# An audio tower with a mixture of experts on one core: expert tiles of 512, 256 and 128 slots in place of 512 and 256

## What was changed

The stage now has 20 tiles of 512 slots, 8 of 256 and 7 of 128. After five tiles of 512, a tile of 512 and a small one alternate to the end: 512, 256, 512, 256, then 128 and 256 by turns, and the last is of 128. The table arithmetic counts remainders in quarters (67 steps in place of 45, not shown) and its first reach test starts lower. In a tile of 128, four up chunks fill one PSUM bank side by side and ScalarE applies four relus of 128 columns into one row of 512. VectorE casts and subtracts that row at once, two rows in a tile. The down chunks 0 to 3 come after all eight up chunks, 4 to 7 after the first up chunk of the next tile. Before its relus, a tile of 128 has the first two weight pieces and the x of the next tile split, then two more pieces; the next tile splits its other four itself behind its first chunk, and its bookkeeping (marks) moves from the end of the tile before to its own second chunk.

```diff
@@ -54,18 +54,20 @@
 PAIR_TOK = 2 * T
 E, FF = 8, 1024
 FC = FF // P
-TS, TH = 512, 256
-R, RH = TS // P, TH // P
-NB, NH = 2 * NTOK // TS, 7
-SIZES = [R, R, R] + [R, R, R, RH] * NH
+TS, TH, TQ = 512, 256, 128
+R, RH, RQ = TS // P, TH // P, TQ // P
+NB, NH, NQ = 20, 8, 7
+SMALL = [RH, RH] + [RQ, RH] * (NQ - 1) + [RQ]
+SIZES = [R] * (NB - len(SMALL)) + [r for s in SMALL for r in (R, s)]
 MAXT = NTOK // TS
 REG = NTOK + TS
-NT = NB + NH
+NT = NB + NH + NQ
 NC = NT
-assert [SIZES.count(r) for r in (R, RH)] == [NB, NH]
+assert [SIZES.count(r) for r in (R, RH, RQ)] == [NB, NH, NQ] and NB * R + NH * RH + NQ * RQ == 2 * NTOK // P + E - 1
...
             def running_number():
@@ -1266,7 +1269,7 @@
     def __init__(self, n):
         self.n, self.s, self.i = n, n % 2, (n + 1) % 4
         self.r = SIZES[n] if self.exists() else R
-        self.col = {R: 0, RH: NB}[self.r] + SIZES[:max(n, 0)].count(self.r)
+        self.col = {R: 0, RH: NB, RQ: NB + NH}[self.r] + SIZES[:max(n, 0)].count(self.r)
...
         return self.n
@@ -1291,7 +1294,7 @@
 
     def ahead(self):
 
-        return {R: FC, RH: 6}[self.prev().r]
+        return {R: FC, RH: 6, RQ: 4}[self.prev().r]
 
     def own(self):
 
@@ -1299,9 +1302,11 @@
 
     def next_pieces(self, c):
 
+        if self.r == RQ:
+            return ((), (), (), (2,), (3,), (), (), ())[c]
         if self.r == RH:
             return ((0,), (1,), (2,), (), (3,), (4,), (5,), ())[c]
-        return (c,)
+        return ((), (0,), (1,), (2,), (3,), (4, 5), (6,), (7,))[c] if self.own() else (c,)
 
     def small(self):
         return self.r < R
@@ -1309,6 +1314,14 @@
     def at(self, per, more=0):
 
         return self.n * per + more
+
+    def casts(self, more=0):
+
+        return sum(2 if r == RQ else FC for r in SIZES[:max(self.n, 0)]) + more
+
+    def cast_of(self, c):
+
+        return self.casts(c // 4 + 1 if self.r == RQ else c + 1)
 
...
         ecl, grp, live, idx_f = (sb(n, [P, NC]) for n in ("ecl", "grp", "live", "idx_f"))
@@ -1387,6 +1399,12 @@
         def acc_of(j, r):
             bank, half = (r, 0) if j.last() else (r // 2, r % 2)
             return acc[j.s][bank][:, half * C:(half + 1) * C]
+
+        def chunk_at(j, c):
+            return (c // 4, slice(c % 4 * P, (c % 4 + 1) * P)) if j.r == RQ else (c % 2, slice(0, j.r * P))
+
+        def rows_at(j, c, r):
+            return (c // 4, slice(c % 4 * P, (c % 4 + 1) * P)) if j.r == RQ else (c % 4, slice(r * P, (r + 1) * P))
 
         block = ctx.enter_context(nc.Block(no_gpsimd_drain=True))
 
@@ -1487,28 +1505,35 @@
 
             def body(j):
                 n, p = j.nxt(), j.prev()
+                if j.r == RQ and n.exists():
+                    act.wait_ge(w_in[n.s], n.in_slot(16, 16))
+                    w_high(n, 0)
+                    w_high(n, 1)
+                    x_high(n, 0)
+                    x_high(n, 1)
                 for c in range(FC):
-                    if c == 0:
-                        for k in j.own()[:-2]:
-                            w_high(j, k)
-                    act.wait_ge(hp_done, j.at(FC, c + 1))
+                    act.wait_ge(hp_done, j.at(FC, FC // 2 * (c // 4 + 1) if j.r == RQ else c + 1))
                     if c == 0:
                         act.wait_ge(b1_done, j.at(1, 1))
-                    if p.exists() or c >= 2:
-                        act.wait_ge(hlo_done, j.at(FC, c - 1))
-                    act.activation(hid[:, c % 2, 0:j.r * P], hp[c % 2][:, 0:j.r * P], ACT.Relu, bias=b1[:, j.s, c:c + 1]).then_inc(hid_done, 1)
+                    if j.r == RQ:
+                        act.wait_ge(hlo_done, j.casts(c // 4 - 1))
+                    elif p.exists() or c >= 2:
+                        act.wait_ge(hlo_done, j.casts(c - 1))
+                    buf, at = chunk_at(j, c)
+                    act.activation(hid[:, buf, at], hp[buf][:, at], ACT.Relu, bias=b1[:, j.s, c:c + 1]).then_inc(hid_done, 1)
                     if c == 0:
-                        for k in j.own()[-2:]:
+                        for k in j.own():
                             w_high(j, k)
                     if n.exists():
                         for k in j.next_pieces(c):
                             act.wait_ge(w_in[n.s], n.in_slot(16, 16))
                             w_high(n, k)
-                    if c == (6 if j.small() else 3) and p.exists():
+                    if c == {R: 3, RH: 6, RQ: 7}[j.r] and p.exists():
                         gated(p)
-                    x_at = 2 if j.small() else 4
-                    if c in (x_at, x_at + 1) and n.exists():
-                        x_high(n, c - x_at)
+                    if j.r != RQ:
+                        x_at = 2 if j.small() else 4
+                        if c in (x_at, x_at + 1) and n.exists():
+                            x_high(n, c - x_at)
 
             tiles(act, body)
             gated(LAST)
@@ -1524,28 +1549,33 @@
                     last.then_inc(xt_done, 1)
 
             def up(j, c):
-                if j.prev().exists() or c >= 2:
+                if j.r == RQ:
+                    pe.wait_ge(hid_done, j.at(FC, c // 4 - 1))
+                elif c == 0 and j.prev().exists() and j.prev().r == RQ:
+                    pe.wait_ge(hid_done, j.at(FC, -4))
+                elif j.prev().exists() or c >= 2:
                     pe.wait_ge(hid_done, j.at(FC, c - 1))
                 if c == 0:
                     pe.wait_ge(xlo_done, j.at(HC, HC))
                 pe.wait_ge(wlo_done, j.at(FC, 2 + 2 * (c * P // PIECE)))
                 n = 0
+                buf, to = chunk_at(j, c)
                 for k in range(HC):
                     at = k * FF + c * P
                     for w_, x_ in ((whi, xhi), (wlo, xhi), (whi, xlo)):
-                        last = pe.matmul(hp[c % 2][:, 0:j.r * P], w_[j.s][:, at:at + P], x_[j.s][:, k, 0:j.r * P], start=n == 0, stop=n == 3 * HC - 1)
+                        last = pe.matmul(hp[buf][:, to], w_[j.s][:, at:at + P], x_[j.s][:, k, 0:j.r * P], start=n == 0, stop=n == 3 * HC - 1)
                         n += 1
                 last.then_inc(hp_done, 1)
 
             def down(j, c):
-                pe.wait_ge(hlo_done, j.at(FC, c + 1))
+                pe.wait_ge(hlo_done, j.cast_of(c))
                 pe.wait_ge(wlo_done, j.at(FC, 5 + c * C // PIECE))
                 if c == 0 and j.prev().exists() and j.prev().prev().exists():
                     pe.wait_ge(y_taken, j.prev().rows())
                 at = W2AT + c * C
                 for r in range(j.r):
                     for n, (h_, w_) in enumerate(((hhi, whi), (hhi, wlo), (hlo, whi))):
-                        last = pe.matmul(acc_of(j, r), h_[:, c % 4, r * P:(r + 1) * P], w_[j.s][:, at:at + C],
+                        last = pe.matmul(acc_of(j, r), h_[:, rows_at(j, c, r)[0], rows_at(j, c, r)[1]], w_[j.s][:, at:at + C],
                                          start=c == 0 and n == 0 and (r % 2 == 0 or j.last()), stop=c == FC - 1 and n == 2 and (r % 2 == 1 or r == j.r - 1), skip_group_check=True)
                 if c == FC - 1:
                     last.then_inc(acc_done, 1)
@@ -1553,21 +1583,27 @@
             def body(j):
                 for c in range(FC):
                     up(j, c)
-                    if c >= 2:
+                    if j.prev().exists() and j.prev().r == RQ and c == 0:
+                        for k in range(FC // 2, FC):
+                            down(j.prev(), k)
+                    elif j.prev().exists() and j.prev().r != RQ and c < 2:
+                        down(j.prev(), c + FC - 2)
+                    elif c >= 2 and j.r != RQ:
                         down(j, c - 2)
-                    elif j.prev().exists():
-                        down(j.prev(), c + FC - 2)
                     if c == (1 if j.small() else 3) and j.nxt().exists():
                         transposes(j.nxt())
+                if j.r == RQ:
+                    for k in range(FC // 2):
+                        down(j, k)
 
             def down_last():
-                pe.wait_ge(hlo_done, LAST.at(FC, FC))
+                pe.wait_ge(hlo_done, LAST.cast_of(FC - 1))
                 pe.wait_ge(wlo_done, LAST.at(FC, FC))
                 for r in range(LAST.r):
-                    for c in (FC - 2, FC - 1):
+                    for c in range(FC // 2, FC):
                         at = W2AT + c * C
                         for n, (h_, w_) in enumerate(((hhi, whi), (hhi, wlo), (hlo, whi))):
-                            last = pe.matmul(acc_of(LAST, r), h_[:, c % 4, r * P:(r + 1) * P], w_[LAST.s][:, at:at + C],
+                            last = pe.matmul(acc_of(LAST, r), h_[:, rows_at(LAST, c, r)[0], rows_at(LAST, c, r)[1]], w_[LAST.s][:, at:at + C],
                                              start=False, stop=c == FC - 1 and n == 2, skip_group_check=True)
                     last.then_inc(acc_done, 1)
 
@@ -1613,6 +1649,12 @@
```

(179 more changed lines are left out.)

79 lines of the change are left out of this document (43 added, 36 removed).

## The computation

```python
h = two stride-2 low-pass wavelet filters of 8 taps (x)         # (32, 192, 256)
h = h + attn(layernorm(h))     # RWKV: k, r by 256x256 weights, WKV scan over 192 steps, Wo
h = h + ffn(layernorm(h))
# ffn: 8 experts, the best 2 of each token, softmax of their two scores
for e in range(8):
    y = relu(x @ W1[e] + b1[e]) @ W2[e] + b2[e]                  # 256 -> 1024 -> 256
    acc = acc + y * combine[e][..., None]                        # zero for tokens that did not choose e
```

## Where the time went without the edit

| what | value |
|---|---|
| median of 3 runs | 1001.36 us (999.85 to 1003.45) |
| profiled execution | 1002.66 us, span 1000.9 us |
| PE busy | 901.1 us (90%) |
| DVE busy | 793.2 us (79%) |
| ACT busy | 608.0 us (61%) |
| POOL busy | 575.0 us (57%) |
| PE, window 0 to 375 us | 295.39 us busy, granted clock 0.90 |
| PE, each window of 25 us from 375 to 475 us | 25.00 us busy, granted clock 1.00 |
| waits of PE from 440 us on | 4.3 us in 5 for the relu (L1499), 1.2 us in 1 for the low part (L1818) |
| weight split on DVE (L1582) | 240 pieces of 128x512, mean 685 ns |
| scatter-adds of the last tiles (POOL) | 1.55 us each with 0.30 us of issue between them |

### Its profile

How to read it: one execution, slowest core, us unless ns; L and a number is a source line. 1 busy time by engine, 2 the same in 40 slices (tenths; PEclk the granted TensorE clock), 3 DMA queues, 4 the chain that set the end, 5 groups by cost and what they waited for, 6 DMA issues and landing times. The chain is left out here.

```text
span 1000.9 us, 17059 instructions
## 1 busy us (share of the span) xinstructions
PE 901.1 (90%) x5742; PEld 770.2 (77%) x5742; DVE 793.2 (79%) x2036; ACT 608.0 (61%) x1166; POOL 575.0 (57%) x463
## 2 busy tenths in 40 slices
PE   4789878788873799999999999999999999999993
PEld 3465656556553699999989998998998998899993
DVE  2699999999999687777867867787786786878762
ACT  2698888888876355555655635564565564556541
POOL 1113566577765646665756764675674776577533
PEclk8999999999986799999999999999999999999997
DMA  9634353466213145554646655456554655565622
GB/s 317 217 97 157 99 168 124 136 191 179 79 52 135 54 182 159 140 137 130 145 132 188 172 133 134 135 150 212 139 144 137 193 163 142 124 177 130 196 35 32
DMA packets 73295, 144.31 MB, mean 144 GB/s; under 512 B 9069, under 2 KB 62430, under 8 KB 69242
## 3 DMA queue, kind: packets, MB, share of 16 engines
q0 software_dynamic: 31136, 99.92, 37.1%
q1 hardware_dynamic: 42074, 43.30, 13.8%
HBM read 111.36 MB, written 31.83 MB: 143 GB/s over the span
## 5 line engine op out<-in xcount | busy, mean ns | idle before, releaser
L1499 ACT ACTIVATE hid<-hp,b 128x512 f32<-128x512 f32 (+1 forms) x248 | 158.4, 639 | 253.7 <-PE hp L1536 253.1
L1548 PE MATMUL acc<-whi,hhi 128*128 128x256 f32 x876 | 246.2, 281 | 0.0
L1548 PE MATMUL acc<-wlo,hhi 128*128 128x256 f32 x876 | 245.6, 280 | 0.0
L1548 PE MATMUL acc<-whi,hlo 128*128 128x256 f32 x876 | 245.6, 280 | 0.0
L1453 POOL DMA_INDIRECT out_rows<-yout,dest x108 | 182.1, 1686 | 48.9 <-issue 48.9
L1536 PE MATMUL hp<-xhi,whi 128*128 128x512 f32 (+1 forms) x496 | 186.6, 376 | 6.6 <-ACT hid L1499 4.3
L1816 DVE CAST hhi<-hid 128x512 fp32r<-128x512 f32 (+1 forms) x240 | 103.4, 431 | 107.8 <-ACT hid L1499 107.4
L168 POOL DMA_INDIRECT expert_lists<-tokens,slots x96 | 137.8, 1436 | 83.0 <-DVE slots L1081 54.3
L1536 PE MATMUL hp<-xlo,whi 128*128 128x512 f32 (+1 forms) x496 | 183.9, 371 | 0.0
L1536 PE MATMUL hp<-xhi,wlo 128*128 128x512 f32 (+1 forms) x496 | 183.5, 370 | 0.0
L1548 PEld LDWEIGHTS acc<-wlo,hhi 128*128 128x128 f32 x876 | 165.8, 189 | 8.4
(11 more groups left out here) (217 smaller groups left out, 1417.3 us busy)
## 6 DMA issues: line engine op xcount, KB each, us to landing
frames<-in_x SPq DMA_DIRECT2D x32, 512.0 KB
frames<-in_x SPq DMA_DIRECT2D x32, 256.0 KB
token_rows<-xs SPq DMA_DIRECT2D x16, 388.5 KB, 4.5
out_rows<-h SPq DMA_DIRECT2D x16, 384.0 KB, 2.7
expert_lists<-setup SPq DMA_DIRECT2D x12, 280.0 KB
h<-token_rows,tile_tid POOLq DMA_INDIRECT x110
out_rows<-yout,dest POOLq DMA_INDIRECT x110, 4.0
expert_lists<-tokens,slots POOLq DMA_INDIRECT x96, 3.3
```

The costliest lines, as they stand in the source:

```text
L1499: act.activation(hid[:, c % 2, 0:j.r * P], hp[c % 2][:, 0:j.r * P], ACT.Relu, bias=b1[:, j.s, c:c + 1]).then_inc(hid_done, 1)
L1548: last = pe.matmul(acc_of(j, r), h_[:, c % 4, r * P:(r + 1) * P], w_[j.s][:, at:at + C], start=c == 0 and n == 0 and (r % 2 == 0 or j.last ...
```

## Expected

TensorE, busy throughout, was taken to bound the expert stage: -22.6 us of products, +7 for waits on VectorE, perhaps +1 for the table arithmetic and -1.85 in the tail, total -16, gave 985 us, range 975 to 995.

## Measured

Change in run time: +1.6%.

The changed kernel takes 1019.64 us (median of 10 runs, 1017.53 to 1023.59) beside 1004.32 us for the kernel before on the same chips (10 runs, 999.85 to 1008.79): a ratio of 1.0156, 95% interval 1.0131 to 1.0182. It is 1.6% slower where 985 us was forecast. Its profiled execution took 1022.92 us, span 1021.1 us. (The table arithmetic has 69 steps; the description above says 67.)

The account below looks back on a forecast made before the run.

Parts of the forecast that it names:

- the first one: Expert stage: TensorE is busy throughout from 375 us on, its waits after 440 us sum to 5.5 us; products set the length.
- The windows that were to show it full: Expert stage, from 375 us on: every 25 us window shows 25.00 us of TensorE work.
- the 128-wide product: Up products in tiles of 128: no row had one, taken as 0.113 us beside 0.118 for a 256-wide product.
- The rival named as strongest: Tiles of 128: a 128-wide product costs 0.232 us, each tile takes 5.7 us more, kernel near 1,025 us; slower 0.08.
- The worth of the sizes: Expert stage: four tiles of 512 swapped for one of 256 and seven of 128 change TensorE's work by -22.6 us.
- The 1 us wait of VectorE in each small tile: Small tiles: the second cast comes after all other VectorE work, so TensorE waits about 1 us, +7 us in all.
- The table arithmetic: First tile: the longer table arithmetic may add 1 us.
- The tail: Chain of scatter-adds at the end: the last tile sends one block and not two, -1.85 us.

## Looking back

### Why the prediction was wrong

**The main cause.** The changed kernel is slower because it puts a small tile on either side of each of its last 14 tiles of 512, and in such a tile GpSimd issues the gather of the weights for the tile after next last, about 20 us in, behind four scatter-adds, a slot list and the gathers of four blocks of token rows. The weights land 8.7 us later, up to 8 us into the small tile, whose relus and casts queue behind their split. With that one gather issued ahead of the row gathers, and nothing else changed, the changed kernel takes 981.5 us, not 1019.64, and the kernel before takes 998.19, not 1004.93. With the order of its tiles alone changed to alternation, the kernel before takes 1016.12 us, and 996.35 with the early gather as well.

**The step that failed** is the first one: that TensorE is busy throughout the expert stage, so the stage lasts as long as its products. It held nearly for the old order (5.5 us idle in 649.5), where a second tile of 512 stood behind and absorbed most of the lateness; in the new one TensorE stood idle for 31.0 us. The windows that were to show it full ran from 375 to 475 us, ahead of all small tiles (the first starts at 474.4 us). The forecast summed TensorE's work for a new order and asked only VectorE whether it could keep up. It did not follow the weight gather round: gather, landing, split, next index, slot list, next gather. That round sets a pace of 37.1 us for a tile of 512 and a small one, while with the gather ahead of the row gathers TensorE gets through them in 34.0. The page before had the sign of it: ScalarE stood 34.1 us waiting for weights to land, and TensorE's own waits for the relu, 4.3 us in five tiles, sat in the second tile of 512 behind a small one.

**The products were priced rightly.** Forecast for the 128-wide product 0.113 us; measured 3.98/36 = 0.111. The rival named as strongest, that such a product might cost as much as a 512-wide one (0.232 us), did not happen; that its time, near 1,025 us, lies close to the measured one is chance.

**The worth of the sizes was sized rightly.** In the expert stage they were to save 22.6 us and lose 7 to VectorE and 1 to the table. With the early gather, and small tiles alternating with large ones at the end of both, the stage takes 642.9 us with 24 tiles of 512 and 7 of 256, and 628.9 with 20, 8 and 7 of 512, 256 and 128: 14.0 us less, where 14.6 were forecast. TensorE's busy time in it falls by 22.0 us and its idle time grows by 8.0.

**The 1 us wait of VectorE in each small tile** came out as 1.2 us in six tiles once the weights were in time, for the reason given: the second cast stands behind the sums. In the changed kernel it was hidden under waits of 2.5 to 3.6 us for the weights. **The table arithmetic** was to cost 1 us: the first tile takes 24.3 us where it took 22.2. With the old table and only the order changed it took 23.0, so 1 to 2 us are the table's.

**The tail** was to shrink by 1.85 us, as the last tile sends one scatter-add and not two. The time from the first scatter-add behind the last products to the end did shrink from 16.0 to 14.3 us. But that scatter-add starts 3.6 us after the last up product ends, where it started 2.3 us after it before, so from there to the end only 0.4 us were gained (18.3 and 17.9 us).

**The range** of 975 to 995 us allowed for errors in the prices and none for another bound; it holds the kernel with the early gather, not the one that was timed.

**The clock** is not shown to be a cause. TensorE's granted clock was 0.96 on average from 500 to 960 us in the changed kernel, with seven spells at 1.2 in place of 2.4 GHz that each began within 2 us of the end of a wait of 1.7 to 3.6 us, and 1.00 before. With filler products in the waits of the tiles of 128 it was 0.98, and the kernel took 1026.22 us. The Trainium skill ("TensorE: Matmul & The Clock Gate", HAM oscillation) describes a loop that waits for its DMA in each tile and restarts at the lower clock each time, and adds up a cost for it. The dips are in this trace; here the shorter time at half clock brought no gain, as the loop set the pace, and the runs decide.

### What to carry to other kernels

Before tiles are made smaller or put in another order, follow each double-buffered transfer once round its loop (what must be done before it is issued, what stands ahead of it on the issuing engine, its landing, its use) and compare that length with the work of the tiles it spans: a loop that a row of large tiles hides comes to set the pace when the tiles shrink. When no engine is busier than before in a stretch and the kernel is slower, look for such a loop before you look for an engine; on an engine that issues many transfers in order, try the longest transfer with the earliest need first: here that was worth 38 us. The Trainium skill ("Perfetto Trace Analysis", Optimization Strategy) says that the same gap repeating can mean too few buffers for the next tile; here the gap repeated in every small tile but the first and shrank to 1.2 us or nothing with the same buffers, by the order of issue alone.

### What the runs showed that was not expected

- Products of fp32r at full clock took 0.232 us at 512 columns, 0.118 at 256 and 0.111 at 128: half the columns again saved only 6%. In a tile of 128 the up products cost almost as much as in one of 256, so it saves 3.4 us by estimate from these rows (24 down products, two transposes, and 0.3 us on its up products).
- More time at full clock did not help: with 39.7 us of the expert stage at half clock the kernel took 1019.64 us, with 22.6 us and filler products 1026.22.
- Taking the relus and casts of the tile of 128 out from behind the wait for the weights made the kernel slower, because the next index was then written later: 1036.68 us.
